# Two rounds of a decoder kernel written out as one program, with loads, preparation and the head of the second round in new places

## The diff under test

The loop is replaced by two rounds written out in one program, without a barrier between the preparation and the rounds or between the rounds. Semaphores that the overlapping parts of the rounds use exist once for each round; the others are shared, and the DMA-issuing engine (SP) clears them in stage F at expert 6. Sample 0 is loaded first, the constants are cut into a head that is needed first and a rest that is loaded later, and each wait names the load it needs. The small preparation moves from the first block to step 7 of stage A (in part for the second round too), its matmul to a piece at step 8. The statistics of the next round's sample 0 move to step 130 of stage F, its norm behind the last product of POOL, and its transpose to step 133 on PE and ACT. The reload of two samples at the end of the last round is gone.

```diff
+_place("A", 8, "F", 0, "cst")
+NEXT_STATS, NEXT_TURN, CLEAR_AT = 130, 133, 6
+CF_HEAD, CB_HEAD = CF["rope_q"], CB["spread0"]
...
             @block.sync
             def _(sp):
-                sp.dma_start(cf[:], const_f).then_inc(ld_const, 16)
-                sp.dma_start(cb[:], const_b).then_inc(ld_const, 16)
-                sp.dma_start(first[:], w_first).then_inc(ld_const, 16)
-                sp.dma_start(X[:], x[0]).then_inc(ld_x, 16)
+                for s in range(SLOTS):
+                    sp.dma_start(X[:, s], x[0, :, s]).then_inc(ld_x[s], 16)
+                    if s == 0:
+                        sp.dma_start(cf[:, 0:CF_HEAD], const_f[:, 0:CF_HEAD]).then_inc(ld_const, 16)
+                        sp.dma_start(first[:], w_first).then_inc(ld_const, 16)
+                        sp.dma_start(cb[:, 0:CB_HEAD], const_b[:, 0:CB_HEAD]).then_inc(ld_const, 16)
...
+                        if e == CLEAR_AT and rnd + 1 < ROUNDS:
+                            sp.wait_ge(rs["f_hi"], FT1)
+                            sp.wait_ge(rs["f_gbc"], 1)
+                            sp.wait_ge(rs["f_acc"], 1)
+                            for q in shared.values():
+                                nc.sync.sem_clear(q)
...
+                    for s in range(SLOTS):
+                        sp.wait_ge(rs["piece_free"], NTH["F", s, "Y"] + 1)
+                        if rnd + 1 < ROUNDS:
+                            sp.dma_start(X[:, s], x[rnd + 1, :, s]).then_inc(ld_x[s], 16)
+                        sp.dma_start(out[rnd * SLOTS + s], acc[:, s, :].rearrange("p (t d) -> p t d", d=D)) \
+                            .then_inc(rs["stored"], 16)
...
             @block.tensor
...
-                    for p in FIRST:
-                        piece(*p)
+                    if rnd == 0:
+                        piece(*FIRST[0])
+                    piece(*FIRST[1])
+                    if rnd:
+                        pe.wait_ge(past["f_gbc"], SLOTS * E1)
+                    piece(*FIRST[2])
+                    if rnd:
+                        pe.wait_ge(past["f_gelu"], SLOTS * E1 * FT1)
+                        pe.wait_ge(past["f_acc"], SLOTS * E1)
+                        pe.wait_ge(past["piece_free"], NTH["F", SLOTS - 1, "Y"] + 1)
...
+                        if i == NEXT_TURN and rnd + 1 < ROUNDS:
+                            pe.wait_ge(rs["f_gbc"], SLOTS * E1 - 1)
+                            piece(*FIRST[0], rs=rounds[rnd + 1])
                         pieces("F", i)
...
             @block.vector
...
+                    def prepare_small():
+
+                        if rnd == 0:
+                            dve.wait_ge(ld_small, 2 * 16)
+                            dve.wait_ge(prep_pool, 1)
+                            chain(v.tensor_scalar(padbias[0:S2, :], mask_w[:].bitcast(U8), NEG, None, ALU.mult))
+                        v.tensor_copy(padbias_r[:], padbias[:, rnd * SLOTS:rnd * SLOTS + SLOTS]) \
+                            .then_inc(rs["pad_ready"], 1)
+                        chain(v.memset(ones, 1.0))
+                        if rnd == 0:
+                            v.scalar_tensor_tensor(wFgate[:], keysF[:], 2.0, rwF[:], ALU.mult, ALU.add)
+                            v.tensor_scalar(bqE[:], ones, bE[:, 1:2], None, ALU.mult)
+                            v.tensor_scalar(wD8[:], wDraw[:], GRID, None, ALU.mult).then_inc(prep_dve, 1)
+                            dve.wait_ge(prep_dve, 2)
+                            v.tensor_copy(wD[:], wD8[:]).then_inc(prep_dve, 1)
+                        v.tensor_tensor(keysq, keysF[:], keysF[:], ALU.mult).then_inc(prep_dve, 1)
...
-                    stats(0, range(T), True)
+                    if rnd == 0:
+                        dve.wait_ge(ld_x[0], 16)
+                        stats(0, range(T), True)
+                        dve.wait_ge(ld_const, 48)
                     for p in FIRST:
                         piece(*p)
...
+                        if i == 7:
+                            prepare_small()
...
+                        if i == NEXT_STATS and rnd + 1 < ROUNDS:
+                            dve.wait_ge(ld_x[0], 16 * (rnd + 2))
+                            stats(0, range(T), True, rs=rounds[rnd + 1])
                         pieces("F", i)
...
             @block.gpsimd
...
-                    norm("A", 0)
+                    if rnd == 0:
+                        norm("A", 0)
                     norm("A", 1)
...
-            nc.all_engine_barrier()
-            engines = (nc.sync, nc.scalar, nc.vector, nc.tensor, nc.gpsimd)
-            for n, q in enumerate(rs.values()):
-                engines[n % len(engines)].sem_clear(q)
-            nc.all_engine_barrier()
+                    if rnd + 1 < ROUNDS:
+                        norm("A", 0, rs=rounds[rnd + 1])
```

More of the change, by code:

```diff
@@ L76 @@
 FIRST = [("A", 0, "T"), ("A", 0, "K0"), ("A", 0, "Q0")]
-PIECE_BANK = {("A", 0, "K0"): 4, ("A", 0, "Q0"): 5, ("A", 0, "K1"): 6, ("A", 0, "K2"): 6}
+PIECE_BANK = {("A", 0, "T"): 4, ("A", 0, "K0"): 4, ("A", 0, "Q0"): 5, ("A", 0, "K1"): 6, ("A", 0, "K2"): 6}
 for _i, _s, _p in ((1, 0, "K1"), (2, 0, "Q1"), (4, 0, "V"), (5, 0, "K2"), (6, 0, "Q2"), (11, 0, "K3"), (13, 0, "Q3"),
@@ L188, in _columns @@
     return at
-CF_COLS = _columns(CF, [("ident", P), ("rope_q", 2 * S), ("rope_k", 2 * P), ("rope_ks", 2 * P), ("kcausal", P),
-                        ("headmask", H), ("before", E1 * E1), ("split", 5)])
+CF_COLS = _columns(CF, [("ident", P), ("split", 5), ("rope_q", 2 * S), ("rope_k", 2 * P), ("rope_ks", 2 * P),
+                        ("kcausal", P), ("headmask", H), ("before", E1 * E1)])
 CB_COLS = _columns(CB, [("ident", P), ("causal", S), ("spread0", MT0 * P), ("spread1", E1 * P)])
+CF_HEAD, CB_HEAD = CF["rope_q"], CB["spread0"]
 DSCALE = float(np.float32(DK ** -0.5)) / GRID
@@ L430, in decoder @@
         OaT = at([P, S], F32)
+        wD8 = at([P, 4 * D], I8)
+        ones, keysq = at([P, P], F32), at([P, E1], F32)
         at = carver(shared_bd)
@@ L470, in decoder @@
         w1h, w1l, w2h, w2l = zip(*split_w)
-        ld_const, ld_x, ld_small = sem("ld_const"), sem("ld_x"), sem("ld_small")
+        ld_const, ld_ctx, ld_small, ld_rest = sem("ld_const"), sem("ld_ctx"), sem("ld_small"), sem("ld_rest")
+        ld_x = [sem(f"ld_x{s}") for s in range(SLOTS)]
         c_zeroed = sem("c_zeroed")
         ld_B, ld_C = sem("ld_B"), sem("ld_C")
[L475 to L484, removed]
+        prep_dve, prep_pool = sem("prep_dve"), sem("prep_pool")
+        per_round = """ld_w1 ld_w2 stored vec_step pool_step stats_ready xn_ready piece_full piece_free gmax_ready
+            rank_step glog_ready gexp_ready gates_ready x2_ready a_hi a_s a_max a_m a_st a_exp a_sel
+            a_pv a_otc e_kq e_sub e_exp e_p f_whi f_wlo f_xl f_hi f_lo f_h f_gelu f_gb f_gbc f_dn f_acc
+            f_sum""".split()
+        cleared = """cstats_ready cn_ready k_ready xq_ready dq_ready pad_ready b_q b_qcs b_s b_tanh b_exp
+            b_causal b_pv b_on b_ot b_otc b_out b_xadd c_g c_gub c_silu c_t c_hid c_y c_yc d_qm d_vm d_s
+            d_ya d_yv d_rin d_exp d_p4 d_pT d_ptc d_pv d_z8 d_zq""".split()
+        shared = {n: sem(n) for n in cleared}
+        rounds = [dict(shared, **{n: sem(f"{n}_{rnd}") for n in per_round}) for rnd in range(ROUNDS)]
         vdiag = lambda t: t.rearrange("p t (h c) -> p t h c", c=P + DK)[:, :, :, 0:DK]
@@ L489, in home, with rounded, bf_bank @@
             return bank[PIECE_BANK.get((stage, s, name), 7)]
-        def rounded(j):
+        def rounded(rs, j):
             by_act = j // ACT_ROUNDS + 1
             return (rs["d_yv"], j + 1 - by_act) if j % ACT_ROUNDS else (rs["d_ya"], by_act)
+        def bf_bank(n):
+            return bank[n][:].bitcast(BF16)
         with nc.Block() as block:
@@ L504, in _ @@
                 sp.wait_ge(c_zeroed, 1)
-                sp.dma_start(C[0:S2], ctx_tok_d[0]).then_inc(ld_x, 16)
+                sp.dma_start(C[0:S2], ctx_tok_d[0]).then_inc(ld_ctx, 16)
                 sp.dma_start(small[:], w_small).then_inc(ld_small, 16)
                 sp.dma_start(mask_w[:], mask_t).then_inc(ld_small, 16)
-                for dst, src in ((wBq[:], b_wq), (wBk[:], b_wk), (wBv[:], b_wv), (wBo[:], b_wo)):
+                for dst, src in ((wBv[:], b_wv), (wBk[:], b_wk), (wBq[:], b_wq), (wBo[:], b_wo)):
@@ L509, in _ @@
                     sp.dma_start(dst, src).then_inc(ld_B, 16)
+                sp.dma_start(cf[:, CF_HEAD:], const_f[:, CF_HEAD:]).then_inc(ld_rest, 16)
+                sp.dma_start(cb[:, CB_HEAD:], const_b[:, CB_HEAD:]).then_inc(ld_rest, 16)
                 for dst, src in ((wCg[:], c_g), (wCu[:], c_u), (wCd[:], c_d)):
                     sp.dma_start(dst, src).then_inc(ld_C, 16)
[L512 to L548, removed]
@@ new lines, in _ @@
+                for rnd in range(ROUNDS):
+                    rs = rounds[rnd]
+                    for e in range(E1):
+                        if e or rnd:
```

(120 more changed lines are left out.)

5 lines of the change are left out of this document (1 added, 4 removed).

## What the kernel has to compute

```python
x = x + _L0_attn_ref(_layernorm(x), W_qkv, W_o)                    # stage A: causal attention, 16 heads of 8
x = x + _L0_xattn_ref(_layernorm(x), ctx_1024, ctx_1024, mask, ...)  # B: cross attention, rope, tanh cap, causal
x = x + _L0_ffn_ref(_layernorm(x), w_gate, w_g, w_u, w_d)           # C: 8 experts, top 2, silu
x = x + _L1_attn_ref(_layernorm(x), Wq, Wkv, Wproj, bproj)          # D: attention on a grid of 1/16
x = x + _L1_xattn_ref(ctx_1024, ctx_1024, _layernorm(x), Wk, Wv, bv, Wq, bq, Wo, bo)  # E: 77 keys, one head
x = x + _L1_ffn_ref(_layernorm(x), keys, w1, b1, w2, b2, rw, rb)    # F: 16 experts, top 4, gelu
return x

def _L1_ffn_ref(x, keys, w1, b1, w2, b2, rw, rb):
    dist2 = sum((x[:, :, None, :] - keys) ** 2, axis=-1)
    logits = -dist2 + einsum('bld,ed->ble', x, rw) + rb
    topv, topi = top_k(logits, 4)
    w = softmax(topv)
    hidden = gelu(einsum('bld,efd->blef', x, w1) + b1)
    exp_out = einsum('blef,edf->bled', hidden, w2) + b2
    return sum(w[..., None] * take_along_axis(exp_out, topi), axis=2)
```

## Baseline

| | |
|---|---|
| time, median of 3 runs | 1514.87 us (1513.21 to 1523.07) |
| time of the profiled execution | 1509.27 us |
| its span in the profile | 1507.6 us |
| TensorE (PE) busy | 1275.5 us, 85% |
| VectorE (DVE) busy | 999.9 us, 66% |
| ScalarE (ACT) busy | 768.9 us, 51% |
| GpSimd (POOL) busy | 592.0 us, 39% |
| mean granted TensorE clock | 0.934 |

### Its profile

How to read it: one execution, slowest core, us unless ns; L and a number is a source line. 1 busy time by engine, 2 the same in 40 slices (tenths; PEclk the granted TensorE clock), 3 DMA queues, 4 the chain that set the end, 5 groups by cost and what they waited for, 6 DMA issues and landing times. The chain is left out here.

```text
span 1507.6 us, 22247 instructions
## 1 busy us (share of the span) xinstructions
PE 1275.5 (85%) x6746; PEld 769.9 (51%) x6746; DVE 999.9 (66%) x2568; ACT 768.9 (51%) x1520; POOL 592.0 (39%) x1007
## 2 busy tenths in 40 slices
PE   3899899997776678999848999999977765799997
PEld 1344466543334356777623445665434333567775
DVE  4576554456886757888735765445578767588886
ACT  1455334336775555565414554343267764556663
POOL 3124212105786443444421232111167864334443
PEclk9899999999998788999958999999999997889998
DMA  6000000000000010111010000000000000111111
GB/s 250 1 1 1 1 1 1 1 0 1 2 2 1 15 42 21 49 43 45 15 31 1 2 1 1 1 1 1 1 1 2 2 1 22 35 29 42 43 44 29
DMA packets 16773, 29.41 MB, mean 20 GB/s; under 512 B 1465, under 2 KB 7047, under 8 KB 16263
## 3 DMA queue, kind: packets, MB, share of 16 engines
q1 hardware_dynamic: 16647, 27.92, 5.9%
HBM read 26.86 MB, written 1.05 MB: 19 GB/s over the span
## 5 line engine op out<-in xcount | busy, mean ns | idle before, releaser
L1597 POOL TENSOR_SCALAR hidden_r<-shared_bd 128x512 fp32r<-128x512 f32 x256 | 183.7, 718 | 230.2 <-ACT shared_bd L1121 199.7
L1453 DVE TENSOR_TENSOR hidden_r<-shared_bd,hidden_r 128x512 fp32r<-128x512 f32 x256 | 187.2, 746 | 57.8 <-POOL hidden_r L1597 57.8
L1566 POOL TENSOR_SCALAR shared_acf<-shared_acf,drin 128x512 bf16<-128x512 f32 x256 | 181.8, 710 | 83.8 <-DVE drin L1428 65.3
L1107 ACT ACTIVATE shared_acf<-shared_bd 128x512 f32<-128x512 int8 x256 | 159.9, 626 | 92.4 <-POOL shared_acf L1566 86.1
L884 PE MATMUL low_banks<-cb,shared_acf 128*128 128x128 bf16 x1024 | 109.1, 235 | 91.3 <-DVE shared_bd L1420 49.6
L1121 ACT ACTIVATE shared_bd<-low_banks,small 128x512 f32<-128x512 f32 x172 | 118.2, 688 | 123.1 <-DVE hidden_r L1453 85.8
L884 PEld LDWEIGHTS low_banks<-cb,shared_acf 128*128 128x128 bf16 x1024 | 75.1, 105 | 163.3 <-POOL shared_acf L1566 86.1
L1350 DVE CUSTOM_DVE_ANT_0 low_banks<-low_banks,cb 128x128 f32<-128x128 f32 (+3 forms) x256 | 118.7, 518 | 25.7 <-PE low_banks L725 25.5
L928 PE MATMUL low_banks<-hidden_r,weights_r 128*128 128x512 f32 x256 | 110.7, 432 | 14.3 <-DVE hidden_r L1453 13.6
L1420 DVE COPY shared_bd<-low_banks 128x512 bf16<-128x512 bf16 x256 | 105.5, 415 | 25.7 <-PE low_banks L884 24.0
L930 PE MATMUL low_banks<-hidden_r,weights_r 128*128 128x512 f32 x256 | 103.1, 403 | 0.0
(11 more groups left out here) (256 smaller groups left out, 3134.4 us busy)
## 6 DMA issues: line engine op xcount, KB each, us to landing
w1F<-in_f_w SPq DMA_DIRECT2D x32, 256.0 KB, 2.7
w2F<-in_f_w SPq DMA_DIRECT2D x32, 256.0 KB, 2.7
cf<-in_const_f SPq DMA_DIRECT2D x1, 1034.5 KB, 4.8
cb<-in_const_b SPq DMA_DIRECT2D x1, 1024.0 KB, 6.9
wBk<-in_b_wk SPq DMA_DIRECT2D x1, 1024.0 KB, 9.7
out<-shared_acf SPq DMA_DIRECT2D x4, 256.0 KB, 2.4
X<-in_x SPq DMA_DIRECT2D x4, 256.0 KB, 2.9
small<-in_w_small SPq DMA_DIRECT2D x1, 709.0 KB
```

The source lines that it names most:

```text
L1107: av(Ed[:, j % 4, :], y8[:, j % 4, :], ACT.Exp, scale=1.0 / GRID, accum_out=dsum[:, j % 4:j % 4 + 1]).then_inc(rs["d_exp"], 1)
L1453: v.tensor_tensor(hl[:, j % 3, :], hid1[:, j % 2, :], hh[:, j % 3, :], ALU.subtract) \
L1566: g.tensor_scalar(Pb[:, j % 4, :], Ed[:, j % 4, :], drin[:, j % 4:j % 4 + 1], 8.0, ALU.mult, ALU.add).then_inc(rs["d_p4"], 1)
L1597: g.tensor_scalar(hh[:, i % 3, :], hid1[:, i % 2, :], 1.0, 1.0, ALU.mult, ALU.mult).then_inc(rs["f_hi"], 1)
```

## Measured

Run time went down by 1.6%.

The changed kernel takes 1489.82 us (median of 4 runs, 1489.42 to 1492.66), the kernel before 1518.18 us in the same comparison (4 runs, 1513.21 to 1523.07). The ratio is 0.9844, with a 95% interval of 0.9807 to 0.9882: 1.6% faster.

What follows compares the result with a forecast made beforehand. No throughput bound where the change acts: latency chains behind loads and a barrier head each round. 11.9 + 16.0 + 2.5 - 2.5 + 2 = 29.9 us off 1514.9 gives 1485 us, range 1475 to 1495 us.

Steps and rivals of the forecast that it cites:

- net loss of 0.5 us in stage A: Stage A, both rounds: preparation costing 2.5 us in the sum, against 2 us won by a higher clock.
- Statistics right behind the vector constants: Start of round 1: statistics at about 4.9 us, transpose at 10.1 instead of 22.05 us, 11.9 us off the path.
- Statistics behind the vector add of the tail: Between rounds: statistics behind the add ending at 749.38 us, next transpose at about 754.6 instead of 770.57 us, 16.0 us earlier.
- the tail's own transpose: Last group's output transpose queues behind the new one on TensorE; its residual add falls into a weight wait, counted nothing.
- 2.5 us at the end: End of the kernel: dropping the useless reload and final clearing takes off 2.5 us, an estimate.
- Preparation at 2 us in round 1 and 0.5 us in round 2: First stage's vector queue, 75% busy at its head: preparation there costs about 2 us, then 0.5 us.
- A higher clock at the head of round 2, worth 2 us: Head of round 2, clock 0.53 before: a shorter pause may keep it higher, worth about 2 us.
- The strongest way to the other side: Each first stage: TensorE at half clock some 40 us more, giving back about 20 us a round: 1525 us; slower 0.01.

## Review

### Why the prediction was right, and what in it was not

The forecast was 1485 us with a range of 1475 to 1495 us; the kernel took 1489.8 us. What was measured is a kernel that does the same work with three waits less. In the profiled executions they give 31.2 us: 10.6 us at the start, 16.2 us between the rounds and 4.4 us at the end. Of this, 11.7 us were given back in stage A in that pair of profiles, so that the span fell by 19.5 us. The medians differ by 28 us, and a second comparison of the same two kernels gave 1517.06 and 1493.54 us (ratio 0.9872, interval 0.9815 to 0.9929), 24 us. The mechanism of the forecast is the one measured; that its sum of 29.9 us comes so near the 28 us of the first comparison is in part luck, since it counted on a net loss of 0.5 us in stage A where the profiles lost 11.7 us.

**Statistics right behind the vector constants: right for the transpose, 1.3 us too much for the stage.** The forecast was that the transpose comes 11.9 us earlier, and it did (10.13 instead of 22.05 us). The stage gained only 10.6 us, because the activation-table load of 1.28 us, which before ran while ScalarE waited, stands right ahead of the first activation and now falls between the transpose and its copy. Two waits had stood side by side at the start. With the old load order alone put back the first statistics came at 12.53 us, with the preparation alone put back in front at 15.13 us, against 4.77 us with neither: taking away only one of them would have won 4.3 or 1.7 us of the 12.0 us (the first statistics stood at 16.81 us before).

**Statistics behind the vector add of the tail: right.** Forecast 16.0 us, measured 16.2 us, and the head from the transpose to the first score matmul stayed 7 us long (6.84 instead of 7.03 us), so that the tail's own transpose, which was counted at nothing, did cost nothing. What the forecast did not take apart is why. With the next round's statistics and transpose alone put behind the last output of round 1, and still no barrier, the way from the last but one vector add of round 1 to the first score matmul of round 2 was 16.97 us. With engines that also wait for the store and the reload it was 20.64 us, in the kernel before 28.91 us, and in the changed kernel 12.67 us. So 4.3 us come from moving statistics and transpose ahead of that last output, 3.7 us from not waiting for the transfers, and 8.3 us from leaving out the two barriers, the clearing between them and the branch to the loop's start, each to about half a us, as far as one profile of each can tell. Behind the last barrier two engines stood still for over 4 us with nothing to wait for that the trace shows: SP began the new pass at 760.60 us, ACT at 764.86 us, DVE at 765.27 us. No run leaves out the branch alone. The Trainium skill ("Runtime: NRT & Kernel Launch", section "Instruction fetch mechanics") says that a taken branch out of the fetched pages stalls the engine until the target has been fetched; the trace agrees, with 4.3 us on ACT and 11 instruction packets on the queues between 755 and 767 us.

**2.5 us at the end: too small.** It was 4.4 us (from 8.6 to 4.2 us behind the last transpose of an output on TensorE): the reload and the clearing at the end were pure loss.

**Preparation at 2 us in round 1 and 0.5 us in round 2: right.** With the preparation put back in front, the way between the score matmuls on either side of it was 3.01 instead of 4.72 us in round 1 and 3.02 instead of 3.44 us in round 2: it costs 1.7 and 0.4 us.

**A higher clock at the head of round 2, worth 2 us: wrong.** The step said that a shorter pause may keep TensorE's clock up. The pause fell from 18.3 to 5.3 us, but the clock fell all the same. Stage A of round 2 ran at a mean clock of 0.85 instead of 0.93 and took 150.9 us instead of 141.8 us; in round 1 it was 0.91 instead of 0.93, and 145.5 us instead of 142.0 us. Only a part of this is the clock's, and the trace tells it by where the kernel falls behind in equal instructions. In round 2, of 9.0 us, about 5.4 us were lost under one piece at 1.2 GHz from 809 to 823 us, about 2 us at 778 us, where ScalarE loads its exponential table inside the stage (before, this load stood ahead of it), and about 0.5 us at the preparation. In round 1, of 3.5 us, 1.7 us are the preparation's, 4.2 us were lost under two pieces at 1.2 GHz (48 to 52 and 72 to 79 us), and 2.4 us were gained where the kernel before was the slower one. In a second profile of the same program that piece at 1.2 GHz was gone, and another one, at 885 to 899 us, cost 5.2 us. So the 5 us are not the program's alone: what falls to 1.2 GHz in stage A changes from run to run, and the time with it. In the second comparison the four runs of the changed kernel took 1489.4, 1490.8, 1496.3 and 1502.6 us at mean clocks of 0.937, 0.938, 0.931 and 0.928. With the pause filled with matmuls that nobody reads, the clock stayed at 1.00 from 740 to 752 us instead of 0.72, and the first score matmul of round 2 came 1.9 us sooner behind the last but one vector add. That the pause sets the clock ahead of the head is shown by this; that it sets the clock 50 us later is not. In the time nothing of it is shown: this kernel took 1484.27 us, 26.6 us below the kernel before that ran beside it, and the changed kernel was 28.4 and 23.5 us below in its two comparisons.

Stage A of round 1 takes 143.9 to 145.9 us in all variants, with or without the preparation and at granted clocks from 0.91 to 0.99, where it took 142.0 us before at 0.93. These clocks can't be compared as they stand. In five of the seven profiles, the second one of the changed kernel among them, the granted clock reads 1.00 for the first 10 us of the stage or longer, while the matmuls there take as long as at 1.2 GHz (2.07 us for two projection matmuls instead of 1.12 us). The clock and the preparation account for the 3.5 us of the first profile, as above; for the other profiles this was not added up in full. What stays open is why a piece at 1.2 GHz falls where it does.

The strongest way to the other side, half clock for 40 us more in each stage A, came about in part: at 0.85 over 150.87 us, 45 us were at half clock instead of 20 us at 0.93 over 141.84 us (twice the share that is missing to 1.00), 25 us more in round 2. The forecast's price was 20 us for 40 us, 0.5 us for each. The one piece that stands clear of other losses, 13.7 us long, cost 5.4 us, 0.4 us for each, close to that price; the other 11 us more cost about 1 us together, which is what is left of the 9.0 us that round 2 lost. No piece was tried alone.

### What to carry to other kernels

Take a barrier apart before pricing its removal: the transfers waited for, the clearing, the branch back and the chain of work that starts only behind it are separate prices (here 3.7, 8.3 for the two in the middle, and 4.3 us), and most can be had without overlapping any work. At a start, look for waits that stand side by side, since removing one of them alone uncovers the other. Before a clock figure is compared between runs, hold it against the time of one and the same matmul. When idle time ahead of a stage goes, what had been hiding in it, a table load for instance, comes onto the path.

### What the runs showed of the hardware

Behind the barrier at the end of a loop's body ACT and DVE started 4.3 and 4.7 us after SP (764.86 and 765.27 against 760.60 us) with nothing to wait for that the trace shows, and 11 instruction packets ran on the queues from 755 to 767 us. The program written out, whose engines waited for the same transfers, did without the 8.3 us of barriers, clearing and branch. TensorE's clock fell to 1.2 GHz in stage A in pieces of up to 24 us (from 753.6 to 780 us TensorE was busy for 23.5 of 26.4 us at a mean clock of 0.55), and it lay at different steps in two runs of one program. One piece of 13.7 us cost 5.4 us. The granted clock of a profile can read 1.00 at the head of a program while matmuls run at the lower level: the same two projection matmuls took 2.07 us there in one profile and 1.12 us in another. The Trainium skill ("TensorE: Matmul & The Clock Gate", section "What's actually happening") calls the slow start of a kernel run-variable; here this holds in the middle of a kernel too, and the runs of one program differ by up to 13 us.
